# Depthwise convolution with channel gating on one core: TensorE's steps written out, the fourth bank on VectorE, all tap boxes resident in SBUF

**Profile.** How to read it: one execution, slowest core, us unless ns; L and a number is a source line. 1 busy time by engine, 2 the same in 40 slices (tenths; PEclk the granted TensorE clock), 3 DMA queues, 4 the chain that set the end, 5 groups by cost and what they waited for, 6 DMA issues and landing times.

```text
span 3398.6 us, 178115 instructions
## 1 busy us (share of the span) xinstructions
PE 3152.3 (93%) x82126; PEld 2668.5 (79%) x82126; DVE 1924.2 (57%) x2687; ACT 1424.8 (42%) x3618; POOL 1197.4 (35%) x525
## 2 busy tenths in 40 slices
PE   6999999999999999999899999989999999999975
PEld 6978888787888878778787888878778787887841
DVE  3246566565655656556565655656556565565665
ACT  3644444343444444444344444434444444444410
POOL 3433333333333333333333333333333333333310
PEclk9999999999999999999999999999999999999986
DMA  5379999898998989899899998989899898898988
GB/s 147 120 193 275 264 258 275 230 276 236 276 270 241 277 242 276 242 260 277 227 277 254 269 276 234 277 240 268 246 260 276 248 276 252 254 276 241 278 224 258
DMA packets 468095, 853.54 MB, mean 251 GB/s; under 512 B 41792, under 2 KB 336704, under 8 KB 467776
## 3 DMA queue, kind: packets, MB, share of 16 engines
q1 hardware_dynamic: 467840, 850.08, 87.9%
HBM read 578.85 MB, written 271.06 MB: 250 GB/s over the span
## 4 chain that ended last, share of the span: by engine, by line
PE 73%; ACT 16%; issue 6%; DMA 3%; SPq 2%; DVE 1%; ACTq 0%; DVEq 0%
PE ps_conv L579 69%; ACT Y L354 15%; PE ps_mix L579 2%; DMA out_dram<-xres 2%; PE ps_mix L598 1%; SPq L233 1%; DVE xT L426 0%; DVE zT L432 0%; ACT hi L330 0%; SPq L228 0%; DMA box_scratch<-Y 0%; DVE xres L438 0%; SPq L241 0%; DVE w L498 0%; PE ps_mix L615 0%
## 5 line engine op out<-in xcount | busy, mean ns | idle before, releaser
L301 POOL TENSOR_TENSOR lo<-xT,hi 128x1088 fp32r<-128x1088 f32 x512 | 1191.3, 2327 | 2057.8 <-ACT hi L330 2057.7
L438 DVE SCALAR_TENSOR_TENSOR xres<-ps_mix,obias,xres 128x1024 f32<-128x1024 f32 x512 | 635.2, 1280 | 1269.9 <-PE ps_mix L598 1225.0
L579 PEld LDWEIGHTS ps_conv<-hi,whi 32*128 32x128 f32 x23808 | 903.2, 189 | 339.4 <-ACT Y L354 264.8
L579 PE MATMUL ps_conv<-hi,whi 32*128 32x256 f32 x23808 | 1035.7, 298 | 91.9 <-ACT Y L354 48.3
L330 ACT ACTIVATE hi<-xT 128x1088 fp32r<-128x1088 f32 x512 | 581.9, 1137 | 1043.7 <-DVE xT L426 943.3
L579 PE MATMUL ps_conv<-hi,wlo 32*128 32x256 f32 x23808 | 914.2, 290 | 42.5 <-issue 42.5
L579 PE MATMUL ps_conv<-lo,whi 32*128 32x256 f32 x23808 | 918.4, 291 | 29.9 <-issue 29.9
L579 PEld LDWEIGHTS ps_conv<-hi,wlo 32*128 32x128 f32 x23808 | 856.2, 189 | 44.2 <-issue 44.2
L579 PEld LDWEIGHTS ps_conv<-lo,whi 32*128 32x128 f32 x23808 | 860.7, 189 | 36.9 <-issue 36.5
L354 ACT ACTIVATE Y<-ps_conv 128x512 f32<-128x512 f32 x992 | 600.1, 647 | 605.9 <-PE ps_conv L579 605.9
L426 DVE STREAM_TRANSPOSE xT<-xin 128x544 f32<-128x544 f32 x1024 | 665.7, 706 | 120.9 <-POOL lo L301 120.3
(11 more groups left out here) (62 smaller groups left out, 257.7 us busy)
## 6 DMA issues: line engine op xcount, KB each, us to landing
xin<-in_x_dram SPq DMA_DIRECT2D x256, 1024.0 KB, 5.9
xres<-in_x_dram SPq DMA_DIRECT2D x1024, 256.0 KB, 7.4
out_dram<-xres SPq DMA_DIRECT2D x1024, 256.0 KB, 5.8
boxes<-box_scratch SPq DMA_DIRECT2D x256, 160.0 KB, 6.1
box_scratch<-Y SPq DMA_DIRECT2D x1, 2560.0 KB, 14.5
Y<-in_L_conv_b_dram SPq DMA_DIRECT2D x3, 0.2 KB
Y<-in_L_conv_fc_w_dram SPq DMA_DIRECT2D x2, 1.0 KB
Y<-in_L_conv_w_dram SPq DMA_DIRECT2D x1, 12.2 KB, 2.0
```

Of the source, the lines that this page charges most:

```text
L301: nc.gpsimd.tensor_tensor(lo[:, h, :, 0:KW], xT[:, h], hi[:, h, :, 0:KW].bitcast(f32), ALU.subtract).then_inc(lo_done, 1)
L438: nc.vector.scalar_tensor_tensor(out=xres[:, b], in0=ps_mix[:, m % 2].rearrange("p t e -> p (t e)"), scalar=obias[:, 0:1], in1=xres[:, b], ...
L579: last = mm(bank(c, par, mix)[:, HALF * h:HALF * h + HALF], taps(w, c, par, r, s), windows(src, c, h, r, s), start=(k == 0), stop=(k == LAST))
```

**Starting point.**

| what | value |
|---|---|
| time, median of 3 | 3393.13 us |
| the profiled execution's own time, its span | 3400.43 us, 3398.6 us |
| busy: PE, PEld, DVE, ACT, POOL | 93%, 79%, 57%, 42%, 35% of the span |
| chain that ended last | PE 73%, ACT 16%, issue 6%, DMA 3%, SPq 2% |
| waits in the whole span, PE in ps_conv L579 for issue | 105.7 us, 59 times, longest 3.6 |
| waits in the whole span, PE in ps_conv L579 for ACT Y L354 | 48.3 us, 228 times, longest 0.8 |
| a looped step, 1602 to 1614 us | PE busy 11.79 us, POOL 4.67, DMA share 0.95, 273 GB/s |
| DVE idle before the adds of that stretch (L438) | 4.62 us |
| the sums matmul (L611) of one image and of the next | starts at 1631.1 and 1835.9 us |
| DMA queue q1 (data) | 850.08 MB, 87.9% of 16 engines |
| DMA queue q8 (instructions) | 168 packets, 2.75 MB |
| box loads (boxes<-box_scratch) | 256 of 160 KB |

**Task.**

```python
xm = _dwconv(x, w7, b7, 3) + _dwconv(x, w5, b5, 2) + _dwconv(x, w3, b3, 1)
y = jnp.mean(xm, axis=(2, 3))
y = jax.nn.relu(y @ fc1_w.T + fc1_b)
y = jax.nn.sigmoid(y @ fc2_w.T + fc2_b)
x_se = xm * y[:, :, None, None]
out = jnp.einsum('nchw,oc->nohw', x_se, w1x1[:, :, 0, 0]) + b1x1[None, :, None, None]
return out + x
```

**Change tried.** TensorE's program has no loop any more: every step is written out. The fourth bank of each step is copied and summed by VectorE, at the end of its step; ScalarE keeps three. The boxes hold the taps in fp32 once (not a high and a low part), all 16 are loaded once into SBUF and stay there. ScalarE rounds them into `whi` as before; `wlo` is made by GpSimd as box minus `whi`, between its two `lo` halves, where ScalarE copied it.

```diff
-        boxes = sb("boxes", [P, 2, 2 * BOX])
+        boxes = sb("boxes", [P, NQ, BOX])
...
-            load_box(0, 0)
-            load_box(1, 1)
+            sp.dma_start(boxes[:, 0], b_quads[:, 0]).then_inc(first_box, 16)
+            sp.dma_start(boxes[:, 1:NQ], b_quads[:, 1:NQ]).then_inc(box_loaded, 16)
...
-                    sp.wait_ge(wlo_done, 2 * t + 4)
-                    load_box(qx, 1 - par)
...
+            def w_lo(t, q, par):
+                pool.wait_ge(whi_done, 2 * t + 2)
+                need(pool, wlo_used, t)
+                for put, box in ((middle, box_all), (sides, box_halves)):
+                    nc.gpsimd.tensor_tensor(put(wlo, TAB, 0), box(q), put(whi, 2 * TAB, par * TAB).bitcast(f32),
+                                            ALU.subtract).then_inc(wlo_done, 1)
...
                 if conv:
                     lo_half(t, 1)
+                if conv and ahead:
+                    w_lo(t + 1, (q + 1) % NQ, (q + 1) % 2)
                 if conv and ahead:
                     lo_half(t + 1, 0)
...
-                for c in range(NC):
+                for c in range(NC - 1):
...
-                    nc.scalar.activation(dst, bank(c, q % 2, mix).rearrange("p (j k) -> p k j", k=KW), ACT.Copy,
+                    nc.scalar.activation(kept(ch, odd), bank(c, q % 2, mix).rearrange("p (j k) -> p k j", k=KW), ACT.Copy,
                                          accum_out=sums[:, odd, ch:ch + 1]).then_inc(evac_done, 1)
...
-                    w_lo(t + 1, 1 - par)
...
                 if conv and more(n, q, 1):
                     x_in(t + 1, tt, 1 - par, 1)
+                if conv:
+
+                    ch = NC * q + NC - 1
+                    dve.wait_ge(conv_done, 4 * t + 4)
+                    if mix:
+                        dve.wait_ge(tz_done, 4 * (t - NQ) + 4)
+                    src = bank(NC - 1, par, mix)
+                    nc.vector.tensor_copy(kept(ch, odd), src.rearrange("p (j k) -> p k j", k=KW)
+                                          ).then_inc(last_evac, 1)
+                    nc.vector.reduce_sum(sums[:, odd, ch:ch + 1], src, axis=mybir.AxisListType.X
+                                         ).then_inc(last_evac, 1)
...
-                        if k == 0 and h == 0:
-                            need(pe, evac_done, 4 * t - 3 + c if mix else 4 * t - 7 + c)
+                        if k == 0 and h == 0 and c < NC - 1:
+                            need(pe, evac_done, 3 * t - 2 + c if mix else 3 * t - 5 + c)
+                        if k == 0 and h == 0 and c == NC - 1:
+                            need(pe, last_evac, 2 * t if mix else 2 * t - 2)
...
-                if mix:
-                    first_step(n, odd, conv)
-                else:
-                    step(n, 0, 0, conv, mix)
-                    step(n, 1, 1, conv, mix)
-                    step(n, 2, 0, conv, mix)
-                with pe.Fori(0 if mix else 1, NQ // 2 - 1) as qq:
-                    step(n, 2 * qq + 1, 1, conv, mix)
-                    step(n, 2 * qq + 2, 0, conv, mix)
-                step(n, NQ - 1, 1, conv, mix)
+                for q in range(NQ):
+                    if mix and q == 0:
+                        first_step(n, odd, conv)
+                    else:
+                        step(n, q, q % 2, conv, mix)
```

More of the change, by code:

```diff
@@ L51, in conv_se_kernel @@
     USES = NM // RB
-    bscr = nc.dram_tensor("box_scratch", (C, 32, 2 * BOX), f32).ap()
-    b_quads = bscr.rearrange("(q r) p e -> q (r p) e", r=NC)
+    bscr = nc.dram_tensor("box_scratch", (C, 32, BOX), f32).ap()
+    b_quads = bscr.rearrange("(q r) p e -> (r p) q e", r=NC)
     x_quads = x.rearrange("n (q c) (k r) w -> n q (c k) r w", c=NC, r=RW)
@@ L91, in conv_se_kernel @@
         fc1T = sb("fc1T", [C, P])
-        khi = sb("khi", [C, KS, KS], f32r)
         fc2T = sb("fc2T", [R, 2, P])
@@ L103, in setup @@
             return bass.AP(Y, off, [[YN, parts]] + ap)
-        stage = [setup(0, C, 16 * 2 * BOX), setup(16 * 2 * BOX, C, 16 * 2 * BOX)]
-        stage_all = setup(0, C, 32 * 2 * BOX)
-        TAPS = 32 * 2 * BOX
+        stage = [setup(0, C, 16 * BOX), setup(16 * BOX, C, 16 * BOX)]
+        stage_all = setup(0, C, 32 * BOX)
+        TAPS = 32 * BOX
         k7 = setup(TAPS, C, KS, KS)
@@ L112, in conv_se_kernel @@
         kflip = setup(TAPS + 100, C, KS, KS)
-        klo = setup(TAPS + 150, C, KS, KS)
         bdw = setup(10600, C, 3)
@@ L142, in conv_se_kernel @@
         x_loaded = [sem("x_loaded0"), sem("x_loaded1")]
-        box_loaded = [sem("box_loaded0"), sem("box_loaded1")]
+        first_box = sem("first_box")
+        box_loaded = sem("box_loaded")
         tin_done = sem("tin_done")
@@ L152, in conv_se_kernel @@
         evac_done = sem("evac_done")
+        last_evac = sem("last_evac")
         tz_done = sem("tz_done")
@@ L194, in more, with kept @@
             return q + ahead < NQ or not (isinstance(n, int) and n == N - 1)
+        def kept(ch, odd):
+            return bass.AP(Y, (32 if odd else 1024) * (ch // 2) + ch % 2,
+                           [[YN, P], [1024 if odd else 32, KW], [2, JW]])
         def middle(tab, size, off):
@@ L202, in sides, with box_all, box_halves @@
             return bass.AP(tab, off + 5 * CW + CW // 2, [[size, P], [SUB - CW // 2, 2], [CW, BR], [1, CW // 2]])
[L204 to L208, removed]
+        def box_all(q):
+            return bass.AP(boxes, q * BOX, [[NQ * BOX, P], [1, BOX]])
+        def box_halves(q):
+            return bass.AP(boxes, q * BOX, [[NQ * BOX, P], [CW // 2, 2], [CW, BR], [1, CW // 2]])
         block_ = ctx.enter_context(nc.Block())
@@ L219, in load_x @@
                 sp.dma_start(xin[:, par, :, PAD:PAD + W], x_quads[n, q]).then_inc(x_loaded[par], 16)
-            def load_box(q, par):
-                sp.dma_start(boxes[:, par], b_quads[q]).then_inc(box_loaded[par], 16)
             def load_res(n, m, b):
@@ L241, in _ @@
                 sp.dma_start(dst, src).then_inc(params_loaded, 16)
-            sp.wait_ge(stage_made, 8)
+            sp.wait_ge(stage_made, 4)
             sp.dma_start(bscr.rearrange("c p e -> c (p e)"), stage_all).then_inc(stage_stored, 16)
             sp.wait_ge(stage_stored, 16)
-            load_box(0, 0)
-            load_box(1, 1)
+            sp.dma_start(boxes[:, 0], b_quads[:, 0]).then_inc(first_box, 16)
+            sp.dma_start(boxes[:, 1:NQ], b_quads[:, 1:NQ]).then_inc(box_loaded, 16)
             sp.wait_ge(tin_done, 4)
             load_x(0, 2, 0)
-            sp.wait_ge(wlo_done, 2)
-            load_box(2, 0)
             def step(n, q, conv, mix):
@@ L318, in _ @@
             pool.wait_ge(pads_zeroed, 6)
+            w_lo(0, 0, 0)
             lo_half(0, 0)
@@ L330, in x_hi, with w_hi @@
                 nc.scalar.activation(hi[:, h, :, 0:KW], xT[:, h], ACT.Copy).then_inc(hi_done, 1)
-            def w_hi(t, tt, par):
-                act.wait_ge(box_loaded[par], 16 * tt + 16)
+            def w_hi(t, q, par):
+                act.wait_ge(box_loaded if t else first_box, 16)
                 need(act, conv_done, 4 * t - 4)
[L335 to L343, removed]
+                for put, box in ((middle, box_all), (sides, box_halves)):
+                    nc.scalar.activation(put(whi, 2 * TAB, par * TAB), box(q), ACT.Copy).then_inc(whi_done, 1)
             def evacuate(t, q, odd, mix):
@@ L347, in evacuate @@
                     act.wait_ge(tz_done, 4 * (t - NQ) + 4)
-                for c in range(NC):
+                for c in range(NC - 1):
                     ch = NC * q + c
-                    pair, half = ch // 2, ch % 2
-                    dst = bass.AP(Y, (32 if odd else 1024) * pair + half,
-                                  [[YN, P], [1024 if odd else 32, KW], [2, JW]])
                     act.wait_ge(conv_done, 4 * t + c + 1)
-                    nc.scalar.activation(dst, bank(c, q % 2, mix).rearrange("p (j k) -> p k j", k=KW), ACT.Copy,
+                    nc.scalar.activation(kept(ch, odd), bank(c, q % 2, mix).rearrange("p (j k) -> p k j", k=KW), ACT.Copy,
                                          accum_out=sums[:, odd, ch:ch + 1]).then_inc(evac_done, 1)
@@ L367, in step @@
                 if conv and more(n, q, 1):
-                    w_hi(t + 1, (NQ // 2) * n + (q + 1) // 2, 1 - par)
+                    w_hi(t + 1, (q + 1) % NQ, 1 - par)
                     x_hi(t + 1, 0)
-                    w_lo(t + 1, 1 - par)
                 if conv:
@@ L380, in _ @@
             x_hi(0, 0)
-            w_lo(0, 0)
             images(image)
@@ L393, in _ @@
             dve.wait_ge(kern_summed, 3)
[L394 to L397, removed]
             dve.wait_ge(stage_zeroed, 2)
             for r in range(4):
[L400 to L404, removed]
-                    else:
-                        src = bass.AP(khi, 0, [[KS * KS, C], [0, 8], [KS, KS], [1, KS]]).bitcast(f32)
-                    nc.vector.tensor_copy(taps, src).then_inc(stage_made, 1)
```

(9 more changed lines are left out.)

**Outcome.** New time over old: 1.1457, so slower.

The changed kernel takes 3885.35 us, the median of 4 runs (3864.36 to 3906.69); before took 3391.89 us beside it. The ratio is 1.1457, with a 95% interval of 1.1393 to 1.152: the change costs 494 us.

The account below looks back on a forecast made before the run. The prediction took TensorE to set the pace of the looped steps, busy 11.79 us in each 12.00. It summed 3393 - 130 (fourth bank) + 252 (new code) to about 3515 us, range 3120 to 3760.

Parts of the forecast that it names:

- Slower, because repeats become new code: TensorE's instruction queue: 10.5 MB of written-out code instead of 2.75 MB, some twelve repeated steps an image becoming new; slower 0.60.
- A gain of 130 us from the fourth bank: Looped conv and mix steps: VectorE copying the bank beside ScalarE saves about 0.55 us in each of 240 steps.
- The price of a step of new code: TensorE's formerly repeated steps: fetch stalls cost 1.4 us in each of 180 steps over 15 images, 252 us.
- upper bound of 3.2: A later loop's first pass, full DMA load: 2.16 us a step and half as much again for the clock.
- The range of that price: TensorE's steps of new code: between 0.2 us a step at light DMA load and 3.2 at full load.
- its rival: Stalls belong to entering and leaving loops; straight code arrives in time, some 190 us go, near 3080 us; faster 0.37.
- The lower bound, 0.2 us: Cost a step at light DMA load, beside stalls of 0.78 and 0.67 us in the first image's straight steps.
- only relieves the DMA engines: Load queue: dropping 42 MB of repeated box loads was given no effect beyond the DMA engines, and no term.
- The gains and losses were added up: Whole kernel: 130 us gained at the fourth bank and 252 us lost to new code, summed onto 3393 us.

**Why the prediction was right on the side and wrong on the size.**

The main cause: TensorE's written-out program has to be fetched through DMA engines that are busy with data, and the fetch comes late at about every second packet of code (316 stalls, 644 packets; the stalls lie a multiple of 128 matmuls apart, which is one packet). With the loop alone put back, everything else as changed, the kernel took 3271.53 us instead of 3885.35. The 614 us are 383 us of TensorE standing still and 228 us of longer matmul busy time behind those stalls, of which the lower granted clock makes some 125 us by an estimate.

- **Slower, because repeats become new code: right.** The prediction read the loop as fetched once from the 168 instruction packets and said that 10.5 MB would be fetched instead; it was 644 packets and 10.55 MB. The Trainium skill, "Runtime: NRT & Kernel Launch", section "Instruction fetch mechanics", says that code is refilled in 16 KiB blocks and that TensorE's store holds 128 KiB, 2048 instructions. The trace agrees on the block (16.4 KB a packet). By that page's figure, an estimate, a loop body of two steps, 1280 matmuls and weight loads, fits. The trace shows no second fetch of it: the whole looped program took 168 packets. The same section calls the crossing of a block "mostly hidden" and gives the cost of branches as a reason to unroll. Here the measurement differs: written out alone, this kernel is 1.12 times as long.
- **A gain of 130 us from the fourth bank: right in kind, a little large.** With the loop put back a looped step took 11.44 us instead of 12.00, as forecast. The copy on VectorE alone, with loops, gained 100 us; all parts but the written-out program gained 118.
- **The price of a step of new code, taken at 1.4 us in each of 180 steps, 252 us: the step that failed.** It measured 614 us, 3.4 us a step, just above the upper bound of 3.2 that the prediction had itself read from a loop's first pass. The prediction marked that bound down because a stalled TensorE would lighten the DMA load. The load did fall, the data queue's share from 87.9% to 77.6% of the span, but that relieved the fetch little: before, 168 packets cost 113.6 us of idle, 0.68 us each; after, 644 cost 498.3, 0.77 each. The load had to fall much further: with the data bytes halved and the same written-out program (data share 46.2%), 644 packets cost 54.8 us and the kernel took 3144 us. Not all of the 3.4 us is the price of new code by itself: with TensorE written out and nothing else changed the loss was 398 us, 2.2 us a step, already well above 1.4. The other 1.2 us came with the rest of the change, as told below.
- **The range of that price: read from single stalls, not from whole steps.** The upper bound of 3.2 counted two stalls, of 2.15 and 2.17 us, in the two steps of a first pass, and left out a third of 1.03 us between them. The starts of the mixes in the kernel before show those two steps whole:

```profile
1641.10 1.97 PE L598 MATMUL ps_mix<-zT,w 32*64 32x512 f32 x32
...
1658.43 1.97 PE L598 MATMUL ps_mix<-zT,w 32*64 32x512 f32 x32
...
1674.30 1.11 PE L598 MATMUL ps_mix<-zT,w 32*64 32x512 f32 x16
...
1686.31 1.97 PE L598 MATMUL ps_mix<-zT,w 32*64 32x512 f32 x32
```

They took 17.33 and 15.87 us, and the next, a repeat, 12.01: 4.6 us more each. Averaged over an image the price is lower, and the prediction had it in hand: its rival counted 12.8 us that an image takes beyond 16 times 12.00. Four steps of an image run new code (the first, the two of the first pass, the last), so that is 3.2 us a step, clock included. For 180 steps it makes 576 us, an estimate. That it lies close to the 614 is in part luck: for written-out code alone it is too much (398 us), and the rest of the 614 has other causes. But 252 us was too little for both. The lower bound, 0.2 us, does not follow from the two stalls named for it: 0.78 and 0.67 us in the first image's three straight steps are about 0.5 a step. With the data bytes halved it did come to about 0.2 (54.8 us in 256 steps).

- **Dropping the box loads "only relieves the DMA engines": wrong.** With the box load went a wait of the load queue, which had kept the residual loads off the input load. Put back alone, that wait brought the kernel from 3885 to 3709 us. Beside loops the boxes and the table gained 18 us; beside written-out code the same parts lost 114 us (3770.87 to 3885.35).
- **The gains and losses were added up: they don't add.** With the bank's copy on VectorE, written-out code took 1.1161 of before, without it 1.1199, which are not apart. TensorE's wait for the bank fell from 41.2 to 1.0 us, and its idle time at late fetches rose from 356.0 to 425.4: what it no longer waits for a bank is lost again at a fetch.
- **The rival, that stalls belong to entering and leaving loops: refuted.** A program with no loop had 316 stalls, the one with loops 67.

**What to carry to other kernels.**

A loop on a fast engine is also a store of code. Before writing out a program with many small instructions, take the whole extra time of the steps that already run new code, slower matmuls included (here 12.8 us an image in four steps), and multiply by the steps that will become new code. Here that gives 576 us, on the safe side of the 398 that written-out code cost alone. Don't discount it for feedback that isn't measured. When transfers are dropped, look for the waits that go with them: they may have been pacing other transfers.

**What the runs showed of the hardware that was not expected.**

A fetch's lateness depends strongly on the data load and its shape: the same 644 packets cost 498.3 us of idle at 77.6% data share, 400.5 us at 79.5% with the residual loads held back from the input load, and 54.8 us at 46.2%. The first two move the same 808 MB, so the higher share is the same data in a shorter time: of the two, the kernel that holds the residual loads back was the better.

The stalls cost more than their length: behind a stall of 2.83 us, two sets of 48 matmuls started 2.57 and 2.56 us apart instead of about 1.55, at a granted clock of 0.50. Not every stall does this: after the one of 1.87 us at 1753.86 the next sets started 1.51 us apart, at a granted clock of 1.00. With few stalls, the longest 1.6 us, the granted clock was 0.996 over the whole run.
